# Kernel preparation: query weights' last third loaded once, output weights squared at other places, x turned ahead of two loads

## The diff under test

Wq_up is loaded from ScalarE's queue instead of SyncE's, and its last 64 rows once instead of twice, into partitions 0 to 63. `turn_last` turns them from 64 partitions, writing each turned block twice, with eight transposes of 64 rows in place of four of 128. Wo is loaded from GpSimd's queue, in two pairs. TensorE turns the key weights of group 0 ahead of the down product of tile 0. VectorE scales the key weights first, then makes wdl, and squares the last third of the query weights behind both. The four squares of Wo stand at four places of ScalarE's list instead of one near its end. The sum of the feed-forward squares and that of the output squares go to other banks, queries of group 2 stand ahead of them, and the second feed-forward product goes to another bank. (The hunk heads give lines of the kernel before and after.)

```diff
@@ -413,7 +413,7 @@
         e.wait_ge(s.wfl, 4)
-        if t:
+        if t > 1:
             e.wait_ge(s.od, t)
@@ -492,9 +492,9 @@
-    def sums(lo, hi):
-        e.eng.matmul(m.pO[:, lo:hi], m.ones[:, :], m.SQ[:, lo:hi], start=True, stop=True).then_inc(s.norms, 1)
+    def sums(lo, hi, bank=m.pO):
+        e.eng.matmul(bank[:, lo:hi], m.ones[:, :], m.SQ[:, lo:hi], start=True, stop=True).then_inc(s.norms, 1)
@@ -511,11 +511,21 @@
+    def turn_last(k):
+        e.wait_ge(s.ld_ub, 16)
+        e.wait_ge(*fold_ready(s, k, 1))
+        bank = fold_bank(m, k, 1)
+        for j in range(8):
+            h = j // 2
+            op = e.eng.transpose(bank[:, j * 64:j * 64 + 64], m.ub[0:64, 512 * k + h * 128:512 * k + h * 128 + 128],
+                                 m.ident[0:64, 0:64])
+        op.then_inc(s.wt, 1)
     def turn_queries(k):
...
         turn_w(k, 0, [m.ua[:, 512 * k + h * 128:512 * k + h * 128 + 128] for h in range(4)])
-        e.wait_ge(s.ld_ub, 32)
-        turn_w(k, 1, [m.ub[:, 512 * k + h * 128:512 * k + h * 128 + 128] for h in range(4)])
+        turn_last(k)
@@ -548,8 +558,9 @@
     turn_queries(0)
+    turn_keys(0)
+    e.wait_ge(s.ld_ua, 16)
     tiles.down(0, m.pY[0])
-    turn_keys(0)
     turn_queries(1)
@@ -569,23 +580,21 @@
     tiles.down(1, m.pY[0])
-    e.wait_ge(s.f_sq, 1)
-    e.wait_ge(s.ropeq, 2)
-    sums(2, 3)
-    for c in range(2):
-        turn_f(c)
-    e.wait_ge(s.scale, 2)
     queries.up_pe(2)
     queries.up(2)
-    for c in range(2, 4):
+    e.wait_ge(s.f_sq, 1)
+    sums(2, 3, m.pY[1])
+    for c in range(4):
         turn_f(c)
...
     queries.up(3)
+    e.wait_ge(s.o_sq, 4)
+    e.wait_ge(s.cr, 2)
+    sums(8, 12, m.pY[0])
+    e.wait_ge(s.scale, 2)
     tiles.ffn(0, m.pY[1])
-    tiles.ffn(1, m.pY[1])
-    e.wait_ge(s.o_sq, 4)
-    e.wait_ge(s.ropeq, NG)
-    sums(8, 12)
+    e.wait_ge(s.sco, 1)
+    tiles.ffn(1, m.pY[0])
@@ -947,10 +956,10 @@
     def output_squares(lo, hi):
-        e.wait_ge(s.wt, 3 * NG)
+        e.wait_ge(s.b_sq, 2)
         for c in range(lo, hi):
             e.wait_ge(s.ld_wo[c], 16)
-            square(m.wo[:, 4 * c:4 * c + 4, :], 8 + c, (s.o_sq, c + 1), junk=m.JO)
+            square(m.wo[:, 4 * c:4 * c + 4, :], 8 + c, (s.o_sq, c + 1), junk=m.JB)
@@ -963,6 +972,8 @@
     tiles.ln_root(0)
+    e.eng.dma_start(m.ua[:, :], A["Wq_up"][0:128, :]).then_inc(s.ld_ua, 16)
+    e.eng.dma_start(m.ub[0:64, :], A["Wq_up"][128:192, :]).then_inc(s.ld_ub, 16)
     tiles.norm(0)
@@ -972,9 +983,9 @@
     square(m.ua[:, :], 3, (s.q_sq, 1), scale=m.wq[:, 0:1])
-    turned(0)
     e.wait_ge(s.kvs, 1)
     square(m.kv[:, :, :], 5, (s.q_sq, 2))
+    turned(0)
     e.wait_ge(s.ld_pa, 16)
@@ -990,21 +1001,24 @@
     turned(3)
+    output_squares(0, 1)
     queries.rotated_hi(0)
...
     products_out(2)
+    output_squares(1, 2)
     queries.rotated_hi(1)
...
     e.wait_ge(s.tern, 3)
-    e.wait_ge(s.wt, 3 * NG)
-    square(m.fr[:, :, :], 2, (s.f_sq, 1), junk=m.JO)
+    square(m.fr[:, :, :], 2, (s.f_sq, 1), junk=m.JB)
     tiles.down_out(1, m.pY[0])
...
     tiles.rms_root(1)
+    output_squares(2, 3)
+    tiles.parts_hi(1)
     queries.rotated_hi(2)
     queries.queries_hi(2)
-    tiles.parts_hi(1)
+    output_squares(3, 4)
     tiles.ln_root(2)
@@ -1012,7 +1026,6 @@
     queries.queries_hi(3)
-    output_squares(0, 4)
     tiles.norm(2)
@@ -1334,13 +1347,13 @@
     e.eng.tensor_scalar(m.neg[:, :], m.IV[:, 0:1], -1.0, None, ALU.mult).then_inc(s.scale, 1)
-    e.wait_ge(s.ld_ub, 32)
-    b_squares(m.ub[0:64, :], 4)
+    e.wait_ge(s.ld_kv, 16)
+    e.eng.tensor_scalar(m.kv[:, :, :], m.kv[:, :, :], m.wkv[:, :], None, ALU.mult).then_inc(s.kvs, 1)
     e.wait_ge(s.wdh, 1)
...
                                op0=ALU.mult, op1=ALU.subtract).then_inc(s.wdl, 1)
-    e.wait_ge(s.ld_kv, 16)
-    e.eng.tensor_scalar(m.kv[:, :, :], m.kv[:, :, :], m.wkv[:, :], None, ALU.mult).then_inc(s.kvs, 1)
+    e.wait_ge(s.ld_ub, 16)
+    b_squares(m.ub[0:64, :], 4)
     e.eng.tensor_scalar(m.nwk[:, :], m.nwk[:, :], m.AL[:, 1:2], None, ALU.mult).then_inc(s.nwq, 1)
@@ -1383,9 +1396,9 @@
     products_lo(1)
+    feed_forward(0)
     queries.rotate(0)
     turned(3)
-    feed_forward(0)
     queries.queries_lo(0)
@@ -1395,32 +1408,32 @@
     tiles.stats(2)
+    queries.rotate(2)
     e.wait_ge(s.norms, 3)
-    half(m.G[:, 2:3], m.pO[:, 2:3])
+    half(m.G[:, 2:3], m.pY[1][:, 2:3])
     powers(slice(2, 3), m.G[:, 2:3])
...
     e.wait_ge(s.scale, 2)
-    queries.rotate(2)
     queries.queries_lo(2)
     tiles.parts_lo(1)
+    queries.rotate(3)
     for c in range(4):
...
                                    op0=ALU.mult, op1=ALU.subtract).then_inc(s.wfl, 1)
-    queries.rotate(3)
-    tiles.ln(2)
-    queries.queries_lo(3)
-    tiles.ffn_out(0, m.pY[1])
-    tiles.x_signs(2)
-    tiles.ffn_out(1, m.pY[1])
     e.wait_ge(s.norms, 4)
-    link(e.eng.tensor_reduce(m.B[:, 4:5], m.pO[:, 8:12], AX_X, ALU.max))
+    link(e.eng.tensor_reduce(m.B[:, 4:5], m.pY[0][:, 8:12], AX_X, ALU.max))
     settle()
...
     e.eng.tensor_scalar(m.invo[:, :], m.IV[:, 4:5], 2.0 ** -11, None, ALU.mult).then_inc(s.sco, 1)
+    queries.queries_lo(3)
+    tiles.ln(2)
+    tiles.ffn_out(0, m.pY[1])
+    tiles.ffn_out(1, m.pY[0])
+    tiles.x_signs(2)
@@ -1622,7 +1635,7 @@
-def gpsimd_prologue(e, m, s, A, tiles, queries):
+def gpsimd_prologue(e, m, s, A, tiles, queries, outputs):
     e.eng.memset(m.SQ[:, :], 0.0).then_inc(s.const, 1)
@@ -1640,8 +1653,13 @@
     e.eng.memset(m.mask[:, 256:896], 0.0).then_inc(s.const, 1)
+    e.wait_ge(s.ld_ffn, 32)
+    outputs.load(0)
+    outputs.load(1)
     tiles.rotate_keys(0)
     tiles.keys(0)
+    outputs.load(2)
+    outputs.load(3)
     tiles.x_lo(1)
@@ -1730,7 +1748,7 @@
-class SyncOutputs:
+class Outputs:
@@ -1749,9 +1767,6 @@
         e.eng.dma_start(m.wd[:, :, lo:lo + n], A[w].rearrange("(c p) n -> p c n", p=128)).then_inc(s.ld_down, 16)
-    e.eng.dma_start(m.ua[:, :], A["Wq_up"][0:128, :]).then_inc(s.ld_ua, 16)
-    e.eng.dma_start(m.ub[0:64, :], A["Wq_up"][128:192, :]).then_inc(s.ld_ub, 16)
-    e.eng.dma_start(m.ub[64:128, :], A["Wq_up"][128:192, :]).then_inc(s.ld_ub, 16)
     tiles.turn_x(0)
@@ -1760,12 +1775,8 @@
     load_x(3)
-    outputs.load(0)
-    outputs.load(1)
     tiles.keep(0)
-    outputs.load(2)
     tiles.turn_x(1)
-    outputs.load(3)
@@ -1832,7 +1843,7 @@
                 tiles = SyncTiles(e, m, s)
-                outputs = SyncOutputs(e, m, s, A)
+                outputs = Outputs(e, m, s, A)
                 sync_prologue(e, m, s, A, tiles, outputs)
@@ -1840,7 +1851,8 @@
                 tiles, queries = PoolTiles(e, m, s), PoolQueries(e, m, s)
-                gpsimd_prologue(e, m, s, A, tiles, queries)
+                outputs = Outputs(e, m, s, A)
+                gpsimd_prologue(e, m, s, A, tiles, queries, outputs)
                 gpsimd_attention(e, m, s, tiles, queries)
...
             @block.scalar
```

## The program it belongs to

```python
def reference(x, Wq_down, q_norm_w, Wq_up, Wq_pe, Wkv_down, kv_norm_w, Wkv_up, Wk_pe, k_pe_norm_w, Wo, weight, rram):
    # x (4, 1024, 512); 16 heads, 8 key heads, nope 128, rope 64, v 128
    xn = layernorm(x)
    cQ = rms_norm(xn @ Wq_down, q_norm_w)             # 192 wide
    q_nop = (cQ @ Wq_up).reshape(B, T, 16, 128)       # Wq_up (192, 2048)
    q_pe = (cQ @ Wq_pe).reshape(B, T, 16, 64)         # Wq_pe (192, 1024)
    cKV = rms_norm(xn @ Wkv_down, kv_norm_w)          # 128 wide
    k_nop, v = split(cKV @ Wkv_up, 2)                 # 8 heads, repeated twice
    k_pe = rms_norm(xn @ Wk_pe, k_pe_norm_w)          # one head for all
    q, k = concat(q_nop, rope(q_pe)), concat(k_nop, rope(k_pe))
    attn = softmax(causal(q @ k.T * 192 ** -0.5))
    y = (attn @ v) @ Wo                               # Wo (2048, 512)
    x_q = ternary(xn, 0.33, 0.5)
    w = ternary(weight, 0.2, 0.6) + rram              # (512, 512)
    return x + y + x_q @ w.T
```

## Where the time went without the edit

| | us |
|---|---|
| median of 3 runs (1724.58 to 1725.46) | 1725.2 |
| profiled execution, its own time | 1726.96 |
| its span | 1725.1 |
| TensorE busy (96%) | 1664.7 |
| VectorE busy (77%) | 1328.3 |
| ScalarE busy (66%) | 1131.9 |
| Wq_up, first 128 rows, issue to landing | 11.0 |
| Wq_up, last 64 rows, issue to landing (median of two loads) | 15.1 |
| Wkv_up, issue to landing | 15.6 |
| x turned (transposes), issue to landing (median of three) | 13.6 |

### One profiled run, no edit

The page is one execution under the profiler, slowest core; times in us unless marked ns, Lnnn a source line. Parts: engine busy times, 40 slices in busy tenths (PEclk is TensorE's granted clock), DMA queues, the critical chain, the costliest instruction groups (busy, mean ns, idle before and its releaser), DMA issues.

```text
span 1725.1 us, 30051 instructions
## 1 busy us (share of the span) xinstructions
PE 1664.7 (96%) x9563; PEld 845.1 (49%) x9563; DVE 1328.3 (77%) x3370; ACT 1131.9 (66%) x2464; POOL 581.1 (34%) x1042
## 2 busy tenths in 40 slices
PE   4689999999999999999999999999999999999999
PEld 3445445544554445555454445555454444554444
DVE  5678887778788787887878778777878878777775
ACT  5677766657576666666667667666766766666663
POOL 1223333333333233333433333333333423333330
PEclk9889999999999999999999999999999999999999
DMA  9437878788868988886878988887897888897886
GB/s 265 88 61 141 152 147 148 151 145 146 167 118 158 158 146 164 154 150 115 161 141 160 173 140 146 149 151 139 149 164 136 158 143 150 156 160 141 143 154 128
DMA packets 911881, 255.10 MB, mean 148 GB/s; under 512 B 897385, under 2 KB 899947, under 8 KB 911339
## 3 DMA queue, kind: packets, MB, share of 16 engines
q1 hardware_dynamic: 902336, 235.29, 77.0%
q10 hardware_dynamic: 8938, 15.80, 3.1%
q0 software_dynamic: 448, 2.10, 0.6%
HBM read 20.32 MB, written 8.39 MB: 17 GB/s over the span
## 4 chain that ended last, share of the span: by engine, by line
PE 82%; DVE 6%; issue 5%; ACT 3%; DMA 2%; POOL 1%; SPq 1%; ACTq 0%; DVEq 0%; POOLq 0%
PE bank L638 6%; PE bank L640 6%; PE bank L639 6%; PE bank L641 6%; PE bank L743 6%; PE bank L745 5%; PE bank L744 5%; PE bank L682 5%; PE bank L684 5%; PE bank L683 5%; PE bank L650 4%; DVE F L1451 2%; PE bank L420 2%; PE bank L421 2%; PE bank L456 1%
## 5 line engine op out<-in xcount | busy, mean ns | idle before, releaser
L1027 ACT ACTIVATE P<-P,nm 128x512 f32<-128x512 f32 (+7 forms) x512 | 395.2, 772 | 440.8 <-DVE nm L1437 440.4
L1437 DVE CUSTOM_DVE_ANT_0 P<-bank,mask,neg 128x512 f32<-128x512 f32 (+7 forms) x512 | 399.1, 815 | 267.8 <-PE bank L650 255.0
L1663 POOL TENSOR_SCALAR sn<-sm 128x1 f32<-128x1 f32 x512 | 204.8, 401 | 931.2 <-ACT P L1027 921.0
L1022 ACT ACTIVATE F<-P,rc 128x512 f16<-128x512 f32 (+7 forms) x512 | 379.1, 769 | 86.2 <-DVE rc L1445 57.8
L1451 DVE SCALAR_TENSOR_TENSOR F<-P,rc,F 128x512 f16<-128x512 f32 (+7 forms) x512 | 416.1, 825 | 2.8 <-ACT F L1022 2.4
L638 PE MATMUL bank<-K,Q 128*128 128x512 f16 (+3 forms) x760 | 248.7, 327 | 0.0
L639 PE MATMUL bank<-K,Q 128*128 128x512 f16 (+3 forms) x760 | 248.7, 327 | 0.0
L640 PE MATMUL bank<-K,Q 128*128 128x512 f16 (+3 forms) x760 | 248.7, 327 | 0.0
L641 PE MATMUL bank<-K,Q 128*128 128x512 f16 (+3 forms) x760 | 248.6, 327 | 0.0
L743 PE MATMUL bank<-WO,YH 128*128 128x512 f16 x512 | 194.2, 379 | 3.5 <-DVE YL L1457 2.1
L745 PE MATMUL bank<-WO,YL 128*128 128x512 f16 x512 | 194.0, 379 | 0.0
(11 more groups left out here) (229 smaller groups left out, 2876.4 us busy)
## 6 DMA issues: line engine op xcount, KB each, us to landing
out<-X ACTq DMA_DIRECT2D x31, 256.0 KB, 3.7
X<-in_x ACTq DMA_DIRECT2D x28, 256.0 KB, 3.5
FT<-F SPq DMA_TRANSPOSE x348, 4.3
wo<-in_Wo SPq DMA_DIRECT2D x4, 1024.0 KB, 9.3
V<-CC SPq DMA_DIRECT2D x32, 64.0 KB, 2.7
Q<-QS SPq DMA_TRANSPOSE x128, 4.1
X<-in_x SPq DMA_DIRECT2D x4, 256.0 KB, 7.5
ua<-in_Wq_up SPq DMA_DIRECT2D x1, 1024.0 KB, 11.0
```

The source lines that it names most:

```text
L1022: return e.eng.activation(dst, src, ACT.Copy, scale=scale)
L1027: e.eng.activation(m.P[:, u % 4, 0:w], m.P[:, u % 4, 0:w], ACT.Exp, bias=m.nm[:, u % 8:u % 8 + 1], scale=-1.0, accum_out=m.sm[:, u % 8:u % ...
L1437: e.eng.tensor_tensor_reduce(out=m.P[:, u % 4, 0:w], in0=m.pS[u % 2][:, off:off + w], in1=m.mask[:, 1024 - w:1024], scale=m.neg[:, :], sca ...
```

## Forecast, written ahead of the run

The prediction took TensorE to bound the attention stage, so preparation savings pass almost whole into the time. Start 3.5, squares 5.3 and freed feed-forward product and queries 2 sum to 10.8 us: 1725.2 to 1714.4 us, range 1709 to 1720.

## Timing with the edit

New time over old: 0.9966, so close to no change.

The changed kernel took 1720.58 us (median of 7 runs, 1717.83 to 1721.37) against 1725.85 us for the kernel before in the same session (7 runs, 1724.58 to 1727.30). The ratio is 0.9966, with a 95% interval of 0.9954 to 0.9977. It is faster by 5.3 us by the medians, about half of the 10.8 us forecast. The profiled execution took 1720.58 us, with a span of 1718.8 us against 1725.1. The forecast of 1709 to 1720 us was set against 1725.2 us; by the measured ratio the changed kernel would stand at 1719.3 us there, near its upper end.

The account below looks back on a forecast made before the run.

Parts of the forecast that it names:

- What bounds the rest: Attention stage: bound by TensorE, so a shorter preparation should pass almost whole into the time.
- The start, 3.5 us: Down product of tile 0: can begin near 22 instead of 25.29, about 3.5 us earlier, provided x has landed.
- The squares, net 5.3 us: End of preparation: moving ScalarE's four output-weight squares saves 8.3 us, about 3 back as delay, net 5.3.
- The freed feed-forward product and queries, 2 us: Second feed-forward product no longer waits for first's output, nor group 2 queries for the variation's scale: about 2 us.
- The sum: Whole preparation: 3.5 + 5.3 + 2 = 10.8 us saved, 1725.2 to about 1714.4 us.
- The other side: Start and end: query-weight loads delay ScalarE's normalisation, transposes land late, squares fall on chain: 1727 us; no own chance.

## Looking back

### Why the direction was right and half of the size was missing

The main cause of the measured outcome: the preparation is shorter by two savings, the earlier start with the new order and the moved squares, worth 9.7 us together. The loads of the output weights, which the same change moved to GpSimd's queue, take about 4 us of it back. Their second pair (2 MB) is sent 0.14 us ahead of the transposes of the first tile's compressed rows C, which then need 10.7 us to land instead of 2.4, and the first query product waits for them. With these loads back on SyncE's queue the kernel took 1715.4 us instead of 1720.6. With them left on GpSimd's queue, but the second pair sent only when C had landed, it took 1716.0 us.

- **What bounds the rest.** The prediction held that TensorE bounds the attention stage, so what the preparation saves passes almost whole into the time. Mostly right: of the 9.0 us lead at the down product of tile 2, 6.3 us were left at the end of the span. 1.6 us went by the down product of tile 3, where TensorE waited 1.8 us for a turned x, against 0.2 us before. The rest dwindled over 1.6 ms, and no run isolates it.
- **The start, 3.5 us.** The prediction let the down product begin near 22 us: the load of the key weights would land near 19 us, then they would be scaled and the low parts of the down weights made, and x was taken to have landed by then. The down product began at 22.42 us, and C's transposes were sent 4.3 us earlier than before. But the time was met by luck. VectorE began on the key weights at 15.36 us and was through with both steps at 18.37 us; TensorE then waited for x, which landed at 22.38 us. What the prediction gave as a condition was what set the time. x took 10.8 us to land, instead of 13.6, although it was no longer behind the query weights. With these two loads put back ahead of x, on top of the output weights on SyncE's queue, x took 11.7 instead of 11.2 us, the down product began at 23.2 us instead of 22.0, which is within the spread of equal starts given below, and the kernel took 1715.5 us against 1715.4. There x still lands 2 us sooner than before with one load less (512 KB), which points to that load. The order (keys, then the low parts, then the squares) was needed to use it, as the low parts were done only at 24.59 us before. Neither was run by itself.
- **The step that failed.** The prediction took these 3.5 us at the down product as 3.5 us of the final time and looked at no transfer after it. The loads of the output weights are in the diff, but have no term in the sum. The first query product came only 0.6 us earlier than before (46.95 against 47.55 us), and the next one 1.9 us later. Up to there the start gave 0 or less in the changed kernel; with the output weights on SyncE's queue the query product came at 42.8 us, 4.8 us earlier than before.
- **The squares, net 5.3 us.** The prediction took the whole stretch of 8.3 us as a saving and gave 3 us back. TensorE stood idle for only 4.89 us of it; after it, the first four products of Wo with the values ran at half clock and took 4.0 us up to the fifth, where later groups of four take 2.1. Moved alone in the kernel before, the squares took away both and gave 4.3 us (1720.8 against 1725.1), close to the forecast, but not by its sum. In the changed kernel they gave about 1 us, which the intervals do not tell from nothing: with the squares in one stretch at the end it took 1720.7 us. With the output weights on SyncE's queue they gave 2.6 us (gains of 7.1 and 9.7). Two things make the parts overlap. Once the feed-forward products follow one another, they run beside the stretch, and TensorE waits 2.06 us for the squares instead of 4.89 (with the squares at the end). And in the late lists of the changed kernel two of the moved squares stand on the chain (1.9 us each), one of them only because of the late C: with the output weights on SyncE's queue that square runs in a gap.
- **The freed feed-forward product and queries, 2 us.** No run isolates them. Start and order together, with the squares at the end and the output weights on SyncE's queue, gave 7.1 us where the prediction had 3.5 + 2 = 5.5.
- **The sum.** 10.8 us were forecast; without the collision the change gave 9.7 us. In the total the error is nearly all in the transfer left out, 4.4 us of 5.5, but that is so in part because two others cancel: start and order gave more than their terms (7.1 against 5.5), and the squares on top of them less (2.6 against 5.3).
- **The other side.** The route to a slower kernel had x landing as late as before and all squares on the chain. x landed 2.9 us earlier and two of the four squares were on the chain, so it did not come about. These two stood on it for 3.8 us together, where the prediction had about 3 for all four.

On the queues, the Trainium skill, "DMA: Bandwidth & Descriptors", section "Issuing engines are not separate DMA queues", says that transfers started by the scalar, sync or gpsimd engine end up on the same 16 DMA engines and interleave there. The traces agree: C on SyncE's queue took 10.7 us beside output weights on GpSimd's, and 4.7 us beside none but the first pair's tail. The same page, section "Queues, rings and completion order", says that each DMA engine goes round between the queues it has work for, a packet at a time. That x, with no loads waiting on its own queue but those of two others on the way, still took 10.8 us to land fits this; no run here takes the other queues' loads away, so it is not shown.

The clock was a rival. It is not what separates the kernels. Thirteen of the sixteen feed-forward products of the changed kernel ran at the lower level of 1.2 GHz (0.43 us each, against 0.22 us in the kernel before, at 2.4 GHz), after TensorE had waited 2.71 us. But in the kernel before it was the first four products of Wo with the values that ran at that level, after TensorE had stood idle for 4.89 and 1.46 us (4.0 us up to the fifth product, against 2.1 us in the changed kernel). The mean granted clock of the first 130 us is 0.88 in both. With the output weights on SyncE's queue it was 0.92, and with the query weights put ahead of x on top of that 0.88, and these two kernels took 1715.4 and 1715.5 us.

### What to carry to other kernels

A lead at one step is worth something only if the next transfer on the way is not made slower by the same change, so follow it past every DMA that the diff moves in time, whatever queue that DMA is on. A bulk load belongs where no short, awaited transfer is in flight, and one wait can place it there: the second pair held back until C had landed gave about 4 us. Two savings near one another are not to be added: the long stretch that is taken away may already be hidden once the other saving is made.

### What the runs showed of the hardware that was not expected

- 2 MB of loads sent 0.14 us ahead on another queue raised the landing of a 128-row transpose from 2.4 to 10.7 us, with the next transpose at 9.9 us instead of 2.5 and a 64 KB copy at 8.8 us instead of 3.7. The first 2 MB, sent 5.5 us ahead, were still on their way then; with these alone beside it the first transpose took 4.7 us.
- Being first in its own queue did little for turned x: it landed 9.2 to 11.2 us after its last issue in five kernels with no query weights ahead of it, 11.7 us with them ahead, and 13.6 and 13.7 us in the two kernels that have one load more (the kernel before, and the one with only the squares moved).
- The same lists of instructions start up to 2.3 us apart: the down product of tile 0 began at 22.42 us in the changed kernel and at 20.10 us in the one with the squares at the end, whose lists are the same up to there. A single profile of the start should not be read finer than that.
